# Layer norm statistics two chunks at a time, and half of the input groups turned by DMA instead of TensorE

**Trace summary.** How to read it: one execution, slowest core, us unless ns; L and a number is a source line. 1 busy time by engine, 2 the same in 40 slices (tenths; PEclk the granted TensorE clock), 3 DMA queues, 4 the chain that set the end, 5 groups by cost and what they waited for, 6 DMA issues and landing times.

```text
span 728.3 us, 12402 instructions
## 1 busy us (share of the span) xinstructions
PE 722.6 (99%) x4022; PEld 397.0 (55%) x4022; DVE 281.1 (39%) x650; ACT 473.8 (65%) x623; POOL 282.8 (39%) x153
## 2 busy tenths in 40 slices
PE   8999999999999999999999999999999999999998
PEld 6675545555555555555455554555555555555456
DVE  6977153222433222333322234323233333223551
ACT  5877936766656776566677666577755666866660
POOL 2551804444224444233444432344442344443320
PEclk9999999999999999999999999999999999999999
DMA  7213978676757765466765666676654677656592
GB/s 255 81 63 73 188 159 167 111 134 145 133 122 158 151 126 128 107 137 144 158 144 103 136 134 132 143 153 126 136 128 106 143 158 158 112 122 134 105 179 67
DMA packets 289241, 97.61 MB, mean 134 GB/s; under 512 B 272064, under 2 KB 285120, under 8 KB 289216
## 3 DMA queue, kind: packets, MB, share of 16 engines
q1 hardware_dynamic: 289216, 97.30, 63.4%
HBM read 25.95 MB, written 4.19 MB: 41 GB/s over the span
## 4 chain that ended last, share of the span: by engine, by line
PE 98%; DMA 1%; ACT 0%; SPq 0%; DVE 0%; issue 0%
PE score_ps L957 43%; PE acc_ps L1010 29%; PE acc_ps L1011 15%; PE acc_ps L991 3%; PE score_ps L971 3%; PE g_ps L950 2%; PE g_ps L904 1%; DMA p_hi<-in_Wk 1%; PE acc_ps L1007 0%; PE acc_ps L1008 0%; PE score_ps L939 0%; PE acc_ps L1042 0%; ACT hT_hi L478 0%; SPq L359 0%; ACT a_hi L473 0%; ACT score L487 0%
## 5 line engine op out<-in xcount | busy, mean ns | idle before, releaser
L400 POOL TENSOR_TENSOR p_lo<-score,p_hi 128x1024 f16<-128x1024 f32 x120 | 255.7, 2131 | 377.9 <-ACT p_hi L525 377.3
L1010 PE MATMUL acc_ps<-vv,pT 128*128 128x512 f16 x992 | 324.0, 379 | 0.0
L518 ACT ACTIVATE score<-score,exp_bias,a_norm 128x1024 f32<-128x1024 f32 x128 | 157.5, 1230 | 188.9 <-DVE exp_bias L717 186.6
L1011 PE MATMUL acc_ps<-vv,pT 128*128 128x256 f16 x1024 | 279.1, 273 | 0.0
L1010 PEld LDWEIGHTS acc_ps<-vv,pT 128*128 128x128 f16 x992 | 97.0, 98 | 117.1
L691 DVE CUSTOM_DVE_ANT_0 score<-score_ps,edge_bias 128x1024 f32<-128x1024 f32 (+1 forms) x32 | 38.0, 1190 | 299.2 <-PE score_ps L957 162.4
L691 DVE CUSTOM_DVE_ANT_0 score<-score_ps,edge_bias,row_max 128x1024 f32<-128x1024 f32 (+1 forms) x104 | 125.5, 1210 | 61.6 <-PE score_ps L957 52.8
L957 PE MATMUL score_ps<-hT_lo,gT_hi 128*128 128x512 f16 x480 | 142.8, 379 | 0.0
L957 PE MATMUL score_ps<-hT_hi,gT_hi 128*128 128x512 f16 x480 | 142.8, 379 | 0.0
L957 PE MATMUL score_ps<-hT_hi,gT_lo 128*128 128x512 f16 x480 | 142.8, 379 | 0.0
L525 ACT ACTIVATE p_hi<-score 128x1024 f16<-128x1024 f32 x128 | 135.3, 1057 | 10.7 <-ACT score L518 8.2
(11 more groups left out here) (107 smaller groups left out, 352.3 us busy)
## 6 DMA issues: line engine op xcount, KB each, us to landing
edges<-in_adjT SPq DMA_DIRECT2D x32, 512.0 KB, 3.7
x_res<-in_x SPq DMA_DIRECT2D x32, 128.0 KB, 2.3
out<-y SPq DMA_DIRECT2D x32, 128.0 KB, 2.3
pT<-in_x SPq DMA_DIRECT2D x7, 512.0 KB, 6.6
pT<-p_hi SPq DMA_TRANSPOSE x128, 3.3
pT<-p_lo SPq DMA_TRANSPOSE x128, 3.3
pT<-in_x SPq DMA_DIRECT2D x2, 256.0 KB, 2.9
p_hi<-in_Wq SPq DMA_DIRECT2D x1, 256.0 KB, 3.6
```

The lines of the kernel that those rows point to most:

```text
L400: pool.tensor_tensor(piece(p_lo, g), piece(score(i, par), g), piece(p_hi, g), ALU.subtract).then_inc(lo_ready, 1)
L518: act.activation(piece(score(i, par), g), piece(score(i, par), g), ACT.Exp, bias=exp_bias[:, par:par + 1], scale=a_norm[:, 0:1], accum_out ...
L1010: pe.matmul(acc(par), pT[:, par, 0, c, :], vv[:, c, :], start=(c == 0), stop=False)
L1011: last = pe.matmul(acc(par)[:, 0:D], pT[:, par, 1, c, :], vv[:, c, 0:D], start=False, stop=(c == CHUNKS - 1))
```

**Starting point.**

| | before |
|---|---|
| median of 3 runs | 730.27 us (730.01 to 730.64) |
| profiled execution, its own time | 730.1 us |
| its span in the profile | 728.3 us |
| TensorE busy | 722.6 us (99%) |
| ScalarE busy | 473.8 us (65%) |
| VectorE busy | 281.1 us (39%) |
| GpSimd busy | 282.8 us (39%) |
| chain that ended last | PE 98%, DMA 1% |

**Computes.**

```python
h = jnp.maximum(_layernorm(x, axis=-1), 0.0)          # x: 4096 x 256, f32
q, k, v = h @ Wq.T, h @ Wk.T, h @ Wv.T                # weights 256 x 256
mask = adjacency.T                                    # 4096 x 4096
scores = jnp.where(mask, q @ k.T, -1e30)
attn = jnp.where(mask, softmax(scores, axis=1), 0.0)
return x + attn @ v
```

**Modification.** One `bn_stats` reads two chunks interleaved, so that its even and odd halves are the statistics of the two chunks, and `bn_aggr` goes. `hT_hi` and `hT_lo` are laid out by chunk, then half, then column. Groups 0 to 3 are turned as before. For groups 4 to 7 ScalarE applies the ReLU with the normalisation, `split_h_hi` (ScalarE) and `split_h_lo` (VectorE) make the two f16 parts in natural layout in two buffers each, and SyncE turns them by DMA. Group batches, the places of the statistics, and the waits of GpSimd follow. The core of the diff:

```diff
-    BATCHES = [(g, g + 1) for g in range(6)] + [(6, XGROUPS)]
-    BATCH_AT = {0: 2, 1: 3, 2: 4, 3: 5, 4: 6}
+    BATCHES = [(g, g + 1) for g in range(4)] + [(g, g + 2) for g in range(4, XGROUPS, 2)]
+    BATCH_AT = {0: 2, 1: 3, 2: 4, 3: 5}
+    BY_DMA = 4
...
-        hT_hi = sb("hT_hi", [P, KC, N], F16)
-        hT_lo = sb("hT_lo", [P, KC, N], F16)
+        hT_hi = sb("hT_hi", [P, CHUNKS, KC, P], F16)
+        hT_lo = sb("hT_lo", [P, CHUNKS, KC, P], F16)
...
+        h_hi, h_lo = ([score_bufs[2][:, 2048 + 512 * i:2560 + 512 * i].bitcast(F16) for i in pair]
+                      for pair in ((0, 1), (2, 3)))
...
             load_residual(0)
-            sp.wait_ge(xT_ready, XGROUPS)
+            for g in range(BY_DMA, XGROUPS):
+                for h, hT, ready, turned_h in ((h_hi, hT_hi, h_hi_ready, h_hi_turned), (h_lo, hT_lo, h_lo_ready, h_lo_turned)):
+                    sp.wait_ge(ready, g - BY_DMA + 1)
+                    sp.dma_start_transpose(hT[:, g * XG:(g + 1) * XG, :, :].rearrange("p c k t -> p (c k) t"),
+                                           h[g % 2]).then_inc(turned_h[g - BY_DMA], 16)
+            sp.wait_ge(xT_ready, BY_DMA)
             turn_tile(0, 0)
...
             for g in range(2, LATE_V):
-                pool.wait_ge(rstd_ready, g + 4)
+                pool.wait_ge(rstd_ready, len(BATCHES))
                 split_v_lo(g)
-            pool.wait_ge(rstd_ready, len(BATCHES))
+            pool.wait_ge(h_lo_ready, XGROUPS - BY_DMA)
...
-                    act.activation(x_in[:, c, :], x_in[:, c, :], ACT.Identity, bias=shift_x[:, c:c + 1],
-                                   scale=rstd[:, c:c + 1]).then_inc(xn_ready, 1)
+                    act.activation(x_in[:, c, :], x_in[:, c, :], ACT.Relu if g >= BY_DMA else ACT.Identity,
+                                   bias=shift_x[:, c:c + 1], scale=rstd[:, c:c + 1]).then_inc(xn_ready, 1)
+
+            def split_h_hi(g):
+
+                act.wait_ge(xn_ready, g * XG - HALF)
+                if g - 2 >= BY_DMA:
+                    act.wait_ge(h_lo_ready, g - 1 - BY_DMA)
+                    act.wait_ge(h_hi_turned[g - 2 - BY_DMA], 16)
+                act.activation(h_hi[g % 2], x_in[:, g * XG:(g + 1) * XG, :].rearrange("p c d -> p (c d)"),
+                               ACT.Copy).then_inc(h_hi_ready, 1)
...
-                if g and g in BATCH_AT:
+                if g in (1, 2):
                     batch_std(BATCH_AT[g])
-                if g == 5:
+                if g == 6:
                     act.preload_act_table(ACT.Exp)
-                if g < XGROUPS - 1:
+                if g + 1 < BY_DMA:
                     group_hT_hi(g + 1)
                 if g == 0:
                     batch_std(2)
-                if g < XGROUPS - 2:
+                if g + 2 < XGROUPS:
                     normalise(g + 2)
+                    if g + 2 >= BY_DMA:
+                        split_h_hi(g + 2)
+                if g == 3:
+                    batch_std(5)
...
-                for c in range(g * XG + first, g * XG + end):
+                for c in range(g * XG + first, g * XG + end, 2):
                     if c == HALF:
                         dve.wait_ge(x_loaded[0], 16)
-                    last = dve.bn_stats(stats[:, c, :], x_in[:, c, :])
+                    last = dve.bn_stats(stats[:, c:c + 2, :].rearrange("p c s -> p (c s)"),
+                                        x_in[:, c:c + 2, :].rearrange("p c d -> p d c"))
                 if end == XG:
-                    last.then_inc(stats_ready, 1)
-
-            def mean_and_var(g):
-                dve.wait_ge(stats_ready, g + 1)
-                for c in range(g * XG, (g + 1) * XG):
-                    last = dve.bn_aggr(mean_var[:, c, :], stats[:, c, :])
-                last.then_inc(var_ready, 1)
-
-            def group_stats(g):
-                chunk_stats(g)
-                mean_and_var(g)
+                    last.then_inc(var_ready, 1)
...
+            def split_h_lo(g):
+                dve.wait_ge(h_hi_ready, g - BY_DMA + 1)
+                if g - 2 >= BY_DMA:
+                    dve.wait_ge(h_lo_turned[g - 2 - BY_DMA], 16)
+                dve.tensor_tensor(h_lo[g % 2], x_in[:, g * XG:(g + 1) * XG, :].rearrange("p c d -> p (c d)"),
+                                  h_hi[g % 2], ALU.subtract).then_inc(h_lo_ready, 1)
...
             for g in range(1, XGROUPS):
+                if BY_DMA <= g + 1 < XGROUPS:
+                    split_h_lo(g + 1)
...
+                if g == 3:
+                    chunk_stats(7)
                 if g in BATCH_AT:
                     batch_rstd(BATCH_AT[g])
-                if g < XGROUPS - 1:
+                if g + 1 < BY_DMA:
                     group_hT_lo(g + 1)
-                for h in {1: (4,), 2: (5,), 3: (6, 7)}.get(g, ()):
-                    group_stats(h)
+                for h in {1: (4, 5), 2: (6,)}.get(g, ()):
+                    chunk_stats(h)
...
-                pe.wait_ge(hT_hi_ready, KC * (g + 1))
+                if g < BY_DMA:
+                    pe.wait_ge(hT_hi_ready, KC * (g + 1))
+                else:
+                    pe.wait_ge(h_hi_turned[g - BY_DMA], 16)
                 if g == 1:
                     pe.wait_ge(g_ready, 2)
                 wait_reuse(pe, scores_masked, EARLY * (g - 1))
                 for i in range(EARLY):
-                    early_scores(g, i, [(gT_hi, hT_hi), (gT_lo, hT_hi)], [(gT_hi, hT_lo)], hT_ready)
-                if g + 1 < XGROUPS:
+                    early_scores(g, i, [(gT_hi, hT_hi), (gT_lo, hT_hi)], [(gT_hi, hT_lo)],
+                                 *((hT_ready, g + 1) if g < BY_DMA else (h_lo_turned[g - BY_DMA], 16)))
+                if g + 1 < BY_DMA:
                     turn_x(g + 1)
                 project_v(g)
```

More of the change, by code:

```diff
@@ L119, in attention_layer @@
         neg_a_norm = sb("neg_a_norm", [P, 1], F32)
-        stats = sb("stats", [P, CHUNKS, 6], F32)
-        mean_var = sb("mean_var", [P, CHUNKS, 2], F32)
+        stats = sb("stats", [P, CHUNKS, 3], F32)
+        means, squares_about_mean = stats[:, :, 1], stats[:, :, 2]
         quarter_eps = sb("quarter_eps", [P, 1], F32)
@@ L188, in attention_layer @@
         v_scale_ready = sem("v_scale_ready")
-        stats_ready = sem("stats_ready")
         var_ready = sem("var_ready")
@@ L199, in attention_layer @@
         hT_ready = sem("hT_ready")
+        h_hi_ready = sem("h_hi_ready")
+        h_lo_ready = sem("h_lo_ready")
+        h_hi_turned = [sem(f"h_hi_turned{g}") for g in range(BY_DMA, XGROUPS)]
+        h_lo_turned = [sem(f"h_lo_turned{g}") for g in range(BY_DMA, XGROUPS)]
         v_ps_ready = sem("v_ps_ready")
@@ L286, in xT_half @@
         def xT_half(half):
-            return xT_ps[:, half, :].rearrange("p (k q) -> p k q", k=KC)
+            return xT_ps[:, half, :].rearrange("p (c k q) -> p c k q", k=KC, q=P)
         def first_g_half(n):
@@ L441, in batch_std @@
                 cols = slice(BATCHES[n][0] * XG, BATCHES[n][1] * XG)
-                act.activation(half_std[:, cols], mean_var[:, cols, 1], ACT.Sqrt, bias=quarter_eps[:, 0:1],
-                               scale=0.25).then_inc(std_ready, 1)
+                act.activation(half_std[:, cols], squares_about_mean[:, cols], ACT.Sqrt, bias=quarter_eps[:, 0:1],
+                               scale=0.25 / D).then_inc(std_ready, 1)
             def normalise(g, first=0, end=XG):
@@ L448, in normalise @@
                 for c in range(g * XG + first, g * XG + end):
-                    act.activation(x_in[:, c, :], x_in[:, c, :], ACT.Identity, bias=shift_x[:, c:c + 1],
-                                   scale=rstd[:, c:c + 1]).then_inc(xn_ready, 1)
+                    act.activation(x_in[:, c, :], x_in[:, c, :], ACT.Relu if g >= BY_DMA else ACT.Identity,
[7 more added lines that the diff above has]
+                               ACT.Copy).then_inc(h_hi_ready, 1)
             def hT_hi_of(g, k):
-                act.activation(hT_hi[:, k, g * BANK:(g + 1) * BANK], xT_ps[:, k, :],
+                act.activation(hT_hi[:, g * XG:(g + 1) * XG, k, :], xT_ps[:, k, :].rearrange("p (c q) -> p c q", q=P),
                                ACT.Relu).then_inc(hT_hi_ready, 1)
@@ L476, in first_hT_hi @@
                 act.wait_ge(turned_x, 1)
-                cols = slice(half * HALF * P, (half + 1) * HALF * P)
-                act.activation(hT_hi[:, :, cols], xT_half(half), ACT.Relu).then_inc(hT_hi_ready, 1)
+                chunks = slice(half * HALF, (half + 1) * HALF)
+                act.activation(hT_hi[:, chunks, :, :], xT_half(half), ACT.Relu).then_inc(hT_hi_ready, 1)
             act.wait_ge(inv_a_ready, 1)
@@ L650, in batch_rstd @@
                 step(dve.reciprocal(inv_half_std[:, cols], half_std[:, cols]))
-                step(dve.scalar_tensor_tensor(quotient[:, cols], mean_var[:, cols, 1], LN_EPS, inv_half_std[:, cols],
```

(51 more changed lines are left out.)

**After the run.** Run time went up by 0.63%.

The changed kernel takes 735.02 us (median of six runs, 733.1 to 736.8), the kernel before 730.01 us in the same comparison (729.33 to 730.64). The ratio is 1.0063, with a 95% interval of 1.0049 to 1.0077: slower by 5.0 us. The profiled execution took 735.24 us; its span is 733.4 us, 5.1 us more than before. One run of the kernel before, of 757.26 us at a mean granted clock of 0.949, is left out of every comparison.

What follows compares the result with a forecast made beforehand. TensorE was taken to bound the prologue: PE falls 4.6 us behind at group 4 and gets back 2.6 us at groups 5 to 7, 2.0 us slower plus little for smaller waits: 732.4 us, range 729.8 to 734.6 us.

Steps and rivals of the forecast that it cites:

- What TensorE saves: Prologue, groups 4 to 7: the removed PE transposes save 0.87 us each, 3.5 us together; 726.8 us if nothing waits.
- That groups 5 to 7 have lead enough: Prologue, groups 5 to 7: their DMA transposes have a whole group of lead, so PE gets back 3 x 0.87 = 2.6 us.
- That the first turned half comes late, and why: Group 4 on SyncE: transpose issued behind edge and residual loads at 40.4 us or up to half a microsecond later, landing 44.3 us.
- It therefore falls 4.6 us behind the old schedule: PE at group 4's scores: 4.6 us late, 2.6 us got back at groups 5 to 7, so 2.0 us slower plus little.
- the term of the wait: PE ahead of group 4's scores: waiting for the first turned half puts it 4.6 us behind the old schedule's 39.70 us.
- The value copies: ScalarE in the prologue: v copies come behind the new split, so PE may be free near 40 us instead of 38.8 us.
- The statistics: VectorE: the pairwise statistics save time that is off the path and gain nothing.
- The way to the other side: Group 4: early edge loads, or a transpose passing beside them, bring the half in time: 726.8 us; faster by over 0.2%: 0.16.

**Why the prediction came out as it did.**

The forecast was 732.4 us, 729.8 to 734.6, and slower; the time is 735.02 us. The direction and the wait were right; the sum had no term for TensorE's clock and none for a late start.

**The main cause of the slowdown** is the order of the DMA issues on SyncE: the transposes of the input groups stand behind the edge loads of tiles 2 and 3 and the residual load. The first half of group 4 was split by 37.8 us and its transpose issued at 42.03 us; PE stood still for 3.7 us, and then ran at half the granted clock. With those loads put behind the transposes and nothing else changed, the kernel took 730.5 us instead of 735.0, and from its first score to tile 2 its trace takes 49.61 us instead of 53.58. A second term, which no run ties to the change, is a late start: 2.7 us of the profiled 5.1.

The traces part the two. Behind the start of tile 2 every one of them takes 664.9 to 665.0 us, so a span differs only by when the first score starts and by the time from there to tile 2. The profiled execution is not always one near the median: that of the loads behind the transposes is its slowest, that with 16 matmuls in the wait its fastest.

| kernel | median, us | first score starts, us | from there to tile 2, us |
|---|---|---|---|
| before | 730.01 | 12.20 | 51.11 |
| changed | 735.02 | 14.88 | 53.58 |
| changed, the loads behind the transposes | 730.52 | 15.76 | 49.61 |
| changed, old statistics (one chunk to a `bn_stats`, then `bn_aggr`) | 735.60 | 12.54 | 57.12 |
| changed, 16 matmuls in the wait | 732.44 | 11.58 | 53.09 |
| the same with a longer warming up (17 instead of 12 matmuls ahead of the weights) | 732.07 | 12.93 | 52.84 |
| before, new statistics | 729.35 | 12.09 | 50.31 |

**What TensorE saves.** The forecast took the removed transposes as four times 0.87 us. That held: from the scores of group 5 to those of group 7 it is 10.42 us (52.83 to 63.25 us by the chain), twice 5.21, with no transpose between them, and PE waited for no later transpose. That groups 5 to 7 have lead enough was right.

**That the first turned half comes late, and why.** The forecast put it behind the edge loads, with the issue at 40.4 us and the landing at 44.3 us. It was issued at 42.03 and landed at 46.1 us in a trace that was 2.7 us late from the start, and PE began the scores at 43.24 us in one that was not late, with PE kept busy in the wait. So this step was right to about a microsecond.

**The step that failed: "It therefore falls 4.6 us behind the old schedule, and gets back 3 x 0.87 = 2.6 us ...: 2.0 us slower, plus little for smaller waits".** By this the scores of group 4 start 4.6 us later than before, and each of the three groups behind wins 0.87 us. The sum lets PE run at full rate throughout and start as before. The profiled execution is 5.15 us later than the kernel before when tile 2 starts. Of that, 2.68 us is a late first score. Counted from the first score, the scores of group 4 start 3.77 us later (after 31.27 against 27.50 us), not 4.6; they take 4.06 us instead of 2.59, as the granted clock goes from 1.00 to 0.50 (2.4 to 1.2 GHz) in the wait, which is 1.47 us; and 2.77 us is got back behind them. So two terms were left at nothing, the late start and the clock behind the wait, and the term of the wait was 0.8 us too big, which hid half of the second. Without the late start this execution would have come to about 732.6 us (an estimate, 735.24 less 2.68): near the forecast, but in part by luck, as the 0.8 us too much stood in for the clock.

That the slow scores are the clock's doing was tried with 16 useless matmuls in the wait: the clock stayed at 1.00 and the scores took 3.18 us, still 0.6 us above the usual 2.59, with a wait for the second half in them. The kernel took 732.4 us, 2.6 us less than the changed one; but the traces of the two differ by only 0.5 us from the first score to tile 2, and by 3.3 us ahead of it, where the added matmuls have no part. With the old statistics the low clock lasted longer, and the scores took 5.30 us and the values behind them 3.04 instead of 2.62, 3.1 us in all.

The Trainium skill, page "TensorE: Matmul & The Clock Gate", section "HAM oscillation", tells of a like case: a wait for DMA between groups of matmuls, after which the next group starts at the lower clock. The trace agrees, with 0.50 granted from about 45.4 us until past 48 us behind the wait of 3.7 us.

**The value copies.** The forecast had them come later because ScalarE now splits group 4 first, and took that to be hidden under the wait. PE waited 1.4 us for them ahead of the values of group 3, and in the changed kernel this is indeed followed by the longer wait. Once the longer wait is gone it counts in full: with the loads behind the transposes, this 1.4 us and another 1.2 us for VectorE's low value part eat most of the 3.5 us. From the first score to tile 2 that trace is still 1.5 us shorter than the kernel before (49.61 against 51.11); the late start of part of its runs makes the median level with it (730.52 against 730.08 beside it).

**The statistics.** The forecast took VectorE to be off the path, so that the new statistics gain nothing. That was nearly right: alone they measured 729.35 us, 0.9987 times the kernel before (0.9977 to 0.9997), about 0.7 us. In their trace every value step of groups 1 to 6 takes 2.62 or 2.63 us, where in the kernel before those of groups 1, 2 and 5 take 2.74 to 2.77, and the scores of groups 1 and 2 take 2.59 instead of 2.76 and 2.74; why, no run shows.

**The start.** The profiled execution of the changed kernel was 2.7 us late at its first score, because `Wk` landed 1.06 us later, PE was idle for 2.4 us, and its next products ran at the lower clock. The forecast did not have that. The order of SyncE's loads is not the cause of it, as the trace with the loads behind the transposes starts late too (15.76 us); nor are the new statistics alone (12.09 us, and a mean clock of 1.0 in all ten runs). The changed kernel had a mean clock of 0.993 to 0.998 in its six runs; two of them, at 0.997 and 0.998, took 733.1 and 733.8 us, the other four 734.8 to 736.8. Only one was profiled, so how many of them started late is not shown. A longer warming up, on top of the matmuls in the wait, kept the clock full in seven of seven runs, at 732.1 us.

Whether the change makes a late start likelier stays open. Of 29 other runs of the kernel before, three took 732.1 to 732.4 us at a mean clock of 0.998. With the loads behind the transposes, a kernel that in its trace loses clock at the start alone, five of ten runs had 0.995 to 0.998, against one of the 18 runs of the kernel before beside them; with the 16 matmuls in the wait it was one of five, against two of 11 beside them. The first count points to the change, the second does not.

**The way to the other side** that the forecast named, a half that is there when PE asks, did not happen; and where it was made to happen, by the new order of loads, the time was 730.5 and not 726.8 us, because of the two value waits, 2.6 us, and of a late start in part of the runs.

**What to carry to other kernels.**

When work moves from a busy engine to a DMA queue, read the queue's program order first: a transfer that is ready early still waits for every load that stands before it, and for what those loads wait for, here 4.3 us. A wait of TensorE is to be priced with the work behind it at half the granted clock as well, here 1.5 us on top of a wait of 3.7 (3.1 us with the old statistics), and not with its length alone. Before the gain of removed work is counted, look for the next wait below it, as removing 3.5 us of transposes brought up two waits of 2.6 us together. And before a difference of medians is put down to an edit, compare the traces from a common point behind the start: of the 2.6 us that 16 matmuls seemed to save, the traces show 0.5 us where they could act.

**What the hardware showed unexpectedly.**

The same wait of 3.7 us cost different amounts: in the changed kernel the lower clock held from about 45.4 until between 48 and 49 us, in the version with the old statistics from 45 until beyond 51 us, with 4.06 and 5.30 us for the same twelve matmuls.

VectorE's new subtraction of two operands in SBUF (`split_h_lo`, 128x1024) took 1.21 and 1.22 us twice and 2.08 and 2.47 us twice in the kernel with the loads behind the transposes; both long ones overlap work of GpSimd. The VectorE timeline there:

```profile
44.59 1.22 DVE L692 TENSOR_TENSOR score<-pT,score 128x1024 f16<-128x1024 f32 x1
...
48.50 2.47 DVE L692 TENSOR_TENSOR score<-pT,score 128x1024 f16<-128x1024 f32 x1 [1.35 <-ACT score L470]
50.89 1.21 DVE L698 TENSOR_TENSOR vv<-acc_ps,vv 128x1024 f16<-128x1024 f32 x1
```

GpSimd's timeline:

```profile
44.76 5.13 POOL L418 TENSOR_TENSOR vv<-p_lo,vv 128x1024 f16<-128x1024 f32 x2 [5.18 <-DVE shift_x L674]
```

The slow subtraction stands ahead of VectorE's low value part (L698), and the wait of 1.2 us in group 5 is for that. The Trainium skill, page "GPSIMD Engine Reference", section "1. Specifications", says that the two engines share their SBUF interfaces and that VectorE instructions with two SBUF inputs contend there. The 2.47 against 1.22 us would agree with it; but the subtraction at 44.59 us took 1.22 us although GpSimd's record covers nearly all of it, so the trace does not show that this is the cause (spans on GpSimd are rough).

The loads at the start, issued at the same times in every trace, landed at different times: `Wk` after 4.42 us in the trace with the statistics alone, 4.54 in that of before, 5.32 and 5.60 us in the two with a late start.
